# A new order of the blocks in the second cross-attention, and the maxima's scores in another bank

## The chip, the core and the metric

The kernel runs on one core of a Trainium2 chip. The metric is the device time of one execution in microseconds (us), the median of the runs shown. The engines are TensorE (PE, with its weight loads as PEld), VectorE (DVE), ScalarE (ACT), GpSimd (POOL) and SyncE (SP, which issues the DMAs here). Each works through its own queue of instructions in order and waits on semaphores for the others.

## The reference

A stack of four blocks on x, 16 batches of 256 rows by 256 columns, with a context of 16 x 77 rows. The change touches the third, a gated cross-attention with 8 heads of 64:

```python
def L1_xattn(x, context, Wq, Wk, Wv, Wo, bo):      # HEADS = 8, DIM_HEAD = 64
    q, k, v = split_heads(x @ Wq), split_heads(context @ Wk), split_heads(context @ Wv)
    sim = jnp.einsum('bhid,bhjd->bhij', q, k) * 64 ** (-0.5)
    out = jnp.einsum('bhij,bhjd->bhid', jax.nn.softmax(sim, axis=-1), v)
    return merge_heads(out) @ Wo + bo

x = x + tanh(g_xattn[0]) * L0_xattn(layernorm(x), ctx)
x = x + tanh(g_ffn[0])   * L0_ffn(layernorm(x))
x = x + tanh(g_xattn[1]) * L1_xattn(layernorm(x), ctx)
x = x + tanh(g_ffn[1])   * L1_ffn(layernorm(x))
```

## The kernel before

x stays in SBUF as `xres`. The four parts of the reference run one after another. The third is `late_attention`; keys, queries' weights and values were made ready in the second.

**Work of one batch.** `ln`: mean and variance of 256 rows (DVE, then four small operations on POOL). `xn`: ACT normalises. `xt`: PE transposes xn into PSUM bank X0, ACT rounds it (`xt_hi`), DVE takes the rest (`xt_lo`), as every product of full precision is made of three passes (high by high, high by low, low by high). `q0`, `q1`: PE's query projection, 12 matmuls each, into banks T0 and X0; ACT rounds each into `q_hi`, DVE's two subtractions give the rest into `q_both` and raise `q_split`. `qm` (SP): four DMAs move `q_hi` into `q_both` and `q_max`. `mx0` to `mx3`: scores of coarse precision for the row maxima, two matmuls each (L1211), all into the same bank, from which DVE takes each maximum (L1150) before the next may be written. `mt`: PE transposes the maxima into T0 (L1217), ACT copies them in four pieces into the rows of `q_max` (L1072); the count `mt_copied` rises after the second and after the fourth copy. `s0` to `s3`: the scores proper less the maxima, for two heads each, four matmuls (L1234, L1236) alternately into banks S0 and S1; ACT takes the exponent (L1082). A block s(n) waits for the exponent of s(n-2). `p0` to `p3`: probabilities by values, eight matmuls (L1251) into O0, O1 and X1. `norm` (DVE): division by the denominators. `at0`, `at1`: PE transposes the result, half each, both into T1 (L1265); ACT rounds (L1087), DVE subtracts (L1156). `pr0`, `pr1`: output projection, 12 matmuls each, into T1; DVE then adds it to x (block `pr1` of DVE, L1164).

**Order.** It is written out by hand: `PE_SLOT`, `ACT_SLOT`, `DVE_SLOT`, `POOL_SLOT` and `SP_SLOT` each list the blocks that an engine goes through in one slot. The slots are run through by `slots`, with a few written out at either end and a loop of two in the middle. In slot b a block belongs to batch b (`s`, `p`, `norm`), to b + 1 if it is in `FRONT`, to b - 1 if in `BACK`, and to b + 2 if in `PRE`. So a slot of PE makes queries and maxima of the next batch, scores and values of this one, and the projection of the one before.

**Waits around the change.** `q0` waits for `xt_split`; `mx0` waits for the keys, for the first half of `q_split` and for the maximum ahead of it; `mx1` for both halves of `q_hi`; `s0` for `q_split`, for the moved queries (`hi_in`), and s0 and s1 for the first and second count of `mt_copied`. `at1` waits for DVE's `at0`, since both use T1. `xt` waits until DVE has read the last queries out of X0.

Of the kernel before, what the change touches and what calls it, by code (L numbers as in the profile page):

```python
# [20 lines left out]
P = 128  # L21
# [5 lines left out]
S = 77  # L27
# [49 lines left out]
def stacked_attention(nc, env, wqkv, wo, bq, bk, bv, gbias, gate, picks, ctx_t, x_in):  # L77
# [33 lines left out]
    with ctx:  # L111
# [586 lines left out]
        def _(pe):  # L698
# [103 lines left out]

            slots(pe, PE_SLOT, step)

# [36 lines left out]
def late_attention(nc, env, gbias, gate):  # L841
# [8 lines left out]
    HPC = P // d  # L850
    HP = HEADS // 2
    NP = C // 2
    NG = TT * HEADS // 4
# [4 lines left out]
    T0, T1, X0, X1, S0, S1, O0, O1 = banks  # L858
# [10 lines left out]
    with ctx:  # L869
# [3 lines left out]
        def sem(name):  # L873
# [18 lines left out]
        xn = sb("xn", [P, TT, D])  # L892
# [3 lines left out]
        q_hi = sb("q_hi", [P, 2, C, T], F32R)  # L896
# [5 lines left out]
        maxima = sb("maxima", [P, TT, HEADS])  # L902
# [14 lines left out]
        q_ready, q_rounded, q_split = sem("q_ready"), sem("q_rounded"), sem("q_split")  # L917
        mx_scores, mx_taken, mt_ready, mt_copied = (sem(x) for x in (
            "mx_scores", "mx_taken", "mt_ready", "mt_copied"))
# [2 lines left out]
        at_ready, at_rounded, at_split = sem("at_ready"), sem("at_rounded"), sem("at_split")  # L922
        proj_ready, x_updated = sem("proj_ready"), sem("x_updated")

        PE_SLOT = "s0 s1 q0 at0 s2 q1 mx0 p0 mx1 p1 at1 s3 mx2 p2 mx3 p3 mt pr0 xt pr1".split()
        ACT_SLOT = "s0 s1 q0 at0 q1 s2 at1 s3 xn mt xt".split()
        DVE_SLOT = "ln q0 at0 mx0 q1 mx1 mx2 at1 mx3 norm xt pr1".split()
        POOL_SLOT = "ln xb".split()
        SP_SLOT = "qm kb".split()
        PRE = {"ln", "xn", "xt"}  # L930
        FRONT = {"mt", "qm"} | {f"q{n}" for n in range(NP)} | {f"mx{n}" for n in range(NG)}
        BACK = {"pr0", "pr1"} | {f"at{n}" for n in range(NP)}

        def slots(eng, order, step):
# [158 lines left out]
        def _(dve):  # L1093
# [3 lines left out]
            def step(what, b, par):  # L1097
                if what == "norm":

                    dve.wait_ge(outs, (b + 1) * HP)  # L1100
                    for t in range(TT):
                        o = (O0, O1)[t][:, 0:NEAR * DV].rearrange("p (h v) -> p h v", v=DV)
                        dve.reciprocal(rden[:, t, 0:NEAR], o[:, :, d])
                        last = dve.reciprocal(rden[:, t, NEAR:HEADS], out_of(t, NEAR)[:, d:DV])
                    last.then_inc(den_ready, 1)
                    dve.wait_ge(den_ready, b + 1)
                    for t in range(TT):
# [4 lines left out]
                        last = dve.tensor_scalar(a[:, NEAR, :], out_of(t, NEAR)[:, 0:d], rden[:, t, NEAR:HEADS], None,  # L1112
                                                 ALU.mult)
                    last.then_inc(att_ready, 1)
                elif what == "ln":
                    if not isinstance(b, int):
                        dve.sem_inc(passed, 1)
                    for t in range(TT):
                        last = dve.bn_stats(bn[:, t, :], xtile(b, t))
                    last.then_inc(ln_bn, 1)  # L1120
                    dve.wait_ge(ln_bn, b + 1)
                    if not (isinstance(b, int) and b == 0):

                        dve.wait_ge(ln_nmr, b)
                    dve.sem_inc(passed, 1)
                    for t in range(TT):
                        last = dve.bn_aggr(mv[:, t, :], bn[:, t, :])
                    last.then_inc(ln_stats, 1)
                    if isinstance(b, int) and b == 2:
                        dve.wait_ge(g_done, 1)  # L1130
                        dve.tensor_scalar(gb[:], bo_raw[:], tg[:, 0:1], None, ALU.mult).then_inc(gb_ready, 1)
                elif what == "xt":
                    dve.wait_ge(xt_rounded, b + 1)
                    dve.tensor_tensor(xt_lo[:].rearrange("p a b -> p (a b)"), X0[:, :],
                                      xt_hi[:].rearrange("p a b -> p (a b)").bitcast(F32),
                                      ALU.subtract).then_inc(xt_split, 1)
                elif what in ("q0", "q1"):
                    n = int(what[1])
                    dve.wait_ge(q_rounded, b * NP + n + 1)
                    at = slice(2 * n, 2 * n + 2)  # L1140
                    for a in range(HPC):
                        hi = q_hi[own[a], par, at, :].rearrange("p a b -> p (a b)").bitcast(F32)
                        last = dve.tensor_tensor(q_both[a][across[a], par, at, :].rearrange("p a b -> p (a b)"),
                                                 (T0, X0)[n][own[a], :], hi, ALU.subtract)
                    last.then_inc(q_split, 1)
                elif what in ("mx0", "mx1", "mx2", "mx3"):
                    g = int(what[2])
                    t, h0 = g // (NG // TT), 4 * (g % (NG // TT))
                    dve.wait_ge(mx_scores, b * NG + g + 1)
                    dve.tensor_reduce(maxima[:, t, h0:h0 + 4], T0[:, 0:4 * S].rearrange("p (h s) -> p h s", s=S),  # L1150
                                      AX.X, ALU.max).then_inc(mx_taken, 1)
                elif what in ("at0", "at1"):
                    n = int(what[2])
                    dve.wait_ge(at_rounded, b * NP + n + 1)
                    at = slice(2 * n, 2 * n + 2)
                    dve.tensor_tensor(at_lo[:, at, :].rearrange("p a b -> p (a b)"), T1[:, :],  # L1156
                                      at_hi[:, at, :].rearrange("p a b -> p (a b)").bitcast(F32),
                                      ALU.subtract).then_inc(at_split, 1)
                elif what == "pr1":
                    dve.wait_ge(proj_ready, b + 1)  # L1160
                    dve.wait_ge(biased, b + 1)
                    for t in range(TT):
                        x = xtile(b, t)
                        last = dve.scalar_tensor_tensor(out=x, in0=T1[:, t * D:(t + 1) * D], scalar=tg[:, 0:1],  # L1164
                                                        in1=x, op0=ALU.mult, op1=ALU.add)
                    last.then_inc(x_updated, 1)
# [4 lines left out]
        def _(pe):  # L1171
            def step(what, b, par):
                if what == "xt":
                    pe.wait_ge(ln_xn, b + 1)
                    if not (isinstance(b, int) and b == 0):

                        pe.wait_ge(q_split, b * NP)
                    for c in range(DC):
                        for t in range(TT):
                            last = pe.transpose(X0[:, c * T + t * P:c * T + (t + 1) * P],  # L1180
                                                xn[:, t, c * P:(c + 1) * P], ident[:])
                    last.then_inc(xt_ready, 1)
                elif what in ("q0", "q1"):
                    n = int(what[1])
# [4 lines left out]
                    for c in range(2):  # L1189
                        cols = slice((2 * n + c) * P, (2 * n + c + 1) * P)  # L1190
                        for kc in range(DC):
                            last = three_passes(nc, (T0, X0)[n][:, c * T:(c + 1) * T],
                                                w_hi[:, kc, cols], w_lo[:, kc, cols],
                                                xt_hi[:, kc, :], xt_lo[:, kc, :], kc == 0, kc == DC - 1)
                    last.then_inc(q_ready, 1)
                elif what in ("mx0", "mx1", "mx2", "mx3"):
                    g = int(what[2])
                    t, h0 = g // (NG // TT), 4 * (g % (NG // TT))
                    if g == 0:
                        if isinstance(b, int):  # L1200
                            pe.wait_ge(keys_in[par], (b // 2 + 1) * 64 * HPC)
                        else:
                            pe.wait_ge(keys_in[par], (b - par) * 32 * HPC + 64 * HPC)
                        pe.wait_ge(q_split, b * NP + 1)
                    elif g == 1:
                        pe.wait_ge(q_rounded, (b + 1) * NP)
                    if not (isinstance(b, int) and b == 0 and g == 0):
                        pe.wait_ge(mx_taken, b * NG + g)
                    for n in range(h0 // HPC, h0 // HPC + 2):
                        at = (HPC * n - h0) * S  # L1210
                        last = pe.matmul(T0[:, at:at + HPC * S], q_hi[:, par, n, t * P:(t + 1) * P],  # L1211
                                         kz[:, par, n, :, :].rearrange("p a s -> p (a s)"), start=True, stop=True)
                    last.then_inc(mx_scores, 1)
                elif what == "mt":
                    pe.wait_ge(mx_taken, (b + 1) * NG)
                    for t in range(TT):
                        last = pe.transpose(T0[0:HEADS, t * P:(t + 1) * P], maxima[:, t, :], ident[:])  # L1217
                    last.then_inc(mt_ready, 1)
                elif what in ("s0", "s1", "s2", "s3"):
                    n = int(what[1])  # L1220
                    if n == 0:
                        pe.wait_ge(q_split, (b + 1) * NP)
                        if isinstance(b, int):
                            pe.wait_ge(hi_in[par], (b // 2 + 1) * 32 * HPC)
                        else:
                            pe.wait_ge(hi_in[par], (b - par) * 16 * HPC + 32 * HPC)
# [5 lines left out]
                    for a in range(2):  # L1232
# [3 lines left out]
                        last = pe.matmul(out, kb[:, par, a, 1, n, :], q_max[a][:, par, n, :], start=False, stop=True)  # L1236
                    last.then_inc(scores, 1)
                elif what in ("p0", "p1", "p2", "p3"):
                    n = int(what[1])
# [7 lines left out]
                    for a in range(2):  # L1247
                        h = 2 * n + a
                        for t in range(TT):
                            v = values[0:S, bass.ds(b, 1), h, :].rearrange("p o v -> p (o v)")  # L1250
                            last = pe.matmul(out_of(t, h), prob[0:S, n % 2, a, t * P:(t + 1) * P], v,  # L1251
                                             start=True, stop=True)
                    last.then_inc(outs, 1)
                elif what in ("at0", "at1"):
                    n = int(what[2])
# [6 lines left out]
                    for c in range(2):  # L1262
                        for t in range(TT):
                            cols = slice((2 * n + c) * P, (2 * n + c + 1) * P)
                            last = pe.transpose(T1[:, c * T + t * P:c * T + (t + 1) * P], att[:, t, cols],  # L1265
                                                ident[:])
                    last.then_inc(at_ready, 1)
                elif what in ("pr0", "pr1"):
                    t = int(what[2])
# [1354 lines left out]
```

## Time and profile before

| | |
|---|---|
| runs | 1161.52 us median of 3 (1160.97 to 1162.52) |
| the profiled execution, its own time | 1161.52 us |
| its span, first to last instruction | 1159.7 us |
| mean granted clock of PE | 0.922 of full speed |
| busy, share of the span | PE 86%, PEld 75%, DVE 68%, ACT 54%, POOL 21% |

The profile is of one execution, with a record of each instruction's start and length. A matmul's record counts it as busy until its result is whole, so records of matmuls that follow each other overlap; the distance between starts tells how fast PE issues. "Granted clock" 1.00 is 2.4 GHz, 0.50 is 1.2 GHz. The second attention takes the stretch from about 690 to 934 us.

### The profile page before, as it was taken

To read this page: it belongs to the slowest core of one execution; us is meant where nothing else is said; L and a number is where in the kernel's file an instruction comes from. 1 tells how busy PE (TensorE), PEld (TensorE's weight loads), DVE (VectorE), ACT (ScalarE), POOL (GpSimd) and SP (SyncE) were. 2 spreads that over 40 slices of the span, in tenths; PEclk is the share of its full clock that TensorE was granted. 3 is DMA by queue.
4 is the path that set the end of the run, shared out by engine and by line. 5 is a ranking of instruction groups with operands and counts; after the bars stand their busy time and mean duration, and the time that the engine had idled before them with its cause. 6 is when DMAs were issued, how large, how long until landed. Compare 5 with 4: busy or idle time off the path is not lost. (4 is left out here: it accounts for less than half of the span.)

```text
span 1159.7 us, 20553 instructions
## 1 busy us (share of the span) xinstructions
PE 994.4 (86%) x6833; PEld 869.7 (75%) x6833; DVE 794.1 (68%) x1588; ACT 626.9 (54%) x1087; POOL 238.5 (21%) x423
## 2 busy tenths in 40 slices
PE   6489999998569997835699977999999967999998
PEld 5367777776358876635598966999999956888888
DVE  5357888875349988979769725677777548655662
ACT  4156666665368689969656534666556433222220
POOL 4213333321149100000004211112212023111110
PEclk9799999999669999957699997999999978999999
DMA  6735555444033247679513466555556320000101
GB/s 196 220 103 138 135 133 128 121 123 144 17 140 125 93 146 243 228 284 323 190 45 139 141 231 126 117 125 124 116 122 129 77 82 1 19 19 19 36 19 37
DMA packets 102807, 143.60 MB, mean 124 GB/s; under 512 B 42950, under 2 KB 76742, under 8 KB 100438
## 3 DMA queue, kind: packets, MB, share of 16 engines
q1 hardware_dynamic: 102438, 141.67, 42.4%
q0 software_dynamic: 304, 1.10, 0.3%
q8 instruction: 37, 0.61, 0.2%
q14 instruction: 28, 0.23, 0.1%
HBM read 76.30 MB, written 47.13 MB: 106 GB/s over the span
## 5 line engine op out<-in xcount | busy, mean ns | idle before, releaser
L40 PE MATMUL bank<-f_xt_hi,f_w_hi 128*128 128x512 f32 x320 | 131.2, 410 | 18.2 <-DMA f_xt_lo<-x_spill 9.9
L42 PE MATMUL bank<-f_xt_hi,f_w_lo 128*128 128x512 f32 x320 | 127.9, 400 | 0.0
L41 PE MATMUL bank<-f_xt_lo,f_w_hi 128*128 128x512 f32 x320 | 127.7, 399 | 0.0
L2415 ACT ACTIVATE f_h<-bank,f_b 128x512 f32<-128x512 f32 x64 | 43.3, 692 | 130.3 <-PE bank L42 79.9
L594 ACT ACTIVATE a_prob<-bank 77x512 f32<-77x512 f32 x128 | 72.6, 592 | 31.4 <-PE bank L758 30.9
L660 DVE TENSOR_REDUCE a_maxima<-bank 128x4 f32<-128x308 f32 x128 | 60.4, 472 | 41.7 <-PE bank L733 41.4
L40 PEld LDWEIGHTS bank<-f_xt_hi,f_w_hi 128*128 128x128 f32 x320 | 62.0, 194 | 35.2 <-DMA f_xt_lo<-x_spill 12.4
L40 PE MATMUL bank<-f_w_hi,f_h_hi 128*128 128x256 f32 x256 | 72.6, 284 | 6.9 <-DVE xres L2370 6.9
L755 PE MATMUL bank<-a_stack,a_kb 96*77 96x256 f32 x256 | 70.8, 299 | 4.7 <-ACT a_mt L587 4.7
L42 PE MATMUL bank<-f_w_hi,f_h_lo 128*128 128x256 f32 x256 | 72.3, 282 | 0.0
L41 PE MATMUL bank<-f_w_lo,f_h_hi 128*128 128x256 f32 x256 | 72.2, 282 | 0.0
L42 PEld LDWEIGHTS bank<-f_xt_hi,f_w_lo 128*128 128x128 f32 x320 | 61.6, 193 | 14.1
L41 PEld LDWEIGHTS bank<-f_xt_lo,f_w_hi 128*128 128x128 f32 x320 | 62.2, 194 | 12.4
L733 PEld LDWEIGHTS bank<-a_kb,a_stack 96*128 96x128 f32 x256 | 40.0, 196 | 40.9 <-DVE a_maxima L660 28.8
L758 PE MATMUL bank<-a_mt,a_pick 128*77 128x256 f32 x256 | 67.3, 286 | 0.0
L733 PE MATMUL bank<-a_kb,a_stack 96*128 96x156 f32 x256 | 57.7, 308 | 10.6 <-DVE a_maxima L660 4.5
L1251 PE MATMUL bank<-a_values,a_prob 77*128 (+1 forms) x512 | 66.4, 273 | 0.0
L1529 DVE TENSOR_REDUCE f_gmax<-f_hid 128x1 f32<-128x1024 f32 x48 | 55.6, 1212 | 14.0 <-ACT f_hid L1643 13.8
L40 PE MATMUL bank<-a_wo_hi,a_at_hi 128*128 128x256 f32 x192 | 59.8, 312 | 2.8 <-DVE a_at_lo L664 1.4
L1251 PEld LDWEIGHTS bank<-a_values,a_prob 77*128 77x128 f32 x512 | 62.2, 192 | 0.0
L40 PE MATMUL bank<-f_d_hi,f_o_hi 128*128 128x256 f32 x192 | 56.6, 295 | 4.8 <-DVE f_o_lo L1987 4.8
L1778 PE MATMUL bank<-f_blocks,f_mats 128*128 128x128 f32 x192 | 36.7, 370 | 26.0 <-DMA f_mats<-in_low_steps 25.9
(286 smaller groups left out, 3085.1 us busy)
## 6 DMA issues: line engine op xcount, KB each, us to landing
u_spill<-f_ubuf SPq DMA_DIRECT2D x48, 256.0 KB, 2.4
f_uback<-u_spill SPq DMA_DIRECT2D x24, 512.0 KB, 5.8
a_stack<-a_queries SPq DMA_DIRECT2D x16, 512.0 KB, 4.9
a_q_both<-a_q_hi SPq DMA_DIRECT2D x32, 256.0 KB, 4.3
a_q_max<-a_q_hi SPq DMA_DIRECT2D x32, 256.0 KB, 4.9
a_kb<-a_key_spill SPq DMA_DIRECT2D x96, 77.0 KB, 2.5
f_mats<-in_low_steps SPq DMA_DIRECT2D x12, 512.0 KB, 6.6
xres<-in_x SPq DMA_DIRECT2D x16, 256.0 KB, 4.3
```

The lines of the kernel that those rows point to most:

```text
L40: nc.tensor.matmul(out, w_hi, m_hi, start=start, stop=False)
L41: nc.tensor.matmul(out, w_hi, m_lo, start=False, stop=False)
L42: return nc.tensor.matmul(out, w_lo, m_hi, start=False, stop=stop)
L594: act.activation(prob[0:S, n % 4, :, :].rearrange("p a b -> p (a b)"), (S0, S1)[n % 2][0:S, :], ACT.Exp, scale=SCALE).then_inc(probs, 1)
L660: dve.tensor_reduce(maxima[:, t, 4 * k:4 * k + 4], MX[:, 0:4 * SE].rearrange("p (h s) -> p h s", s=SE)[:, :, 0:S], AX.X, ALU.max).then_inc ...
L733: last = pe.matmul(MX[:, 2 * n * SE:2 * (n + 1) * SE], stack[0:ROWS, par, pair, t * P:(t + 1) * P], kb[0:ROWS, par, :, pair, :], start=Tru ...
L755: pe.matmul(out, kb[0:ROWS, par, a, pair, 0:S], stack[0:ROWS, par, pair, :], start=True, stop=False)
L758: last = pe.matmul(out, pick[:, 2 * pair + a, 0:S], mt[:, par, :], start=False, stop=True)
L1251: last = pe.matmul(out_of(t, h), prob[0:S, n % 2, a, t * P:(t + 1) * P], v, start=True, stop=True)
L1529: dve.tensor_reduce(gmax[:, side, m // 2:m // 2 + 1], hid[:, 2 * g:2 * g + 2, f - 1:f + 1, :], AX.XYZ, op).then_inc(g_maxed, 1)
L1778: last = pe.matmul(bank_of[net][t // 4][:, t % 4 * P:(t % 4 + 1) * P], mats[:, n % NM, t, :], blocks[:, net, t, :], start=True, stop=True)
L2415: act.activation(h[:, n % 2, :], hbank[n % 4][:, :], ACT.Gelu, bias=b1[:, n:n + 1]).then_inc(h_ready, 1)
```

## The change

The three queues of `late_attention` get a new order. On PE, `xt` goes from between `pr0` and `pr1` to the head of the next slot (and from `PRE` to `FRONT`, so that it is still of the same batch in the sequence of work). s2 comes directly behind s0 and s1. q0 and q1 stand together, then at0, p0 and p1, and only then mx0, with at1 between mx0 and mx1. pr0 stands ahead of mx3. ACT and DVE follow: `xt` first, q0 and q1 together, at0 behind q1. The scores for the maxima go into bank X0 in place of T0, in both the writer and the reader. With that the waits change: `xt` waits for the last maximum of the batch before, mx0 for both halves of `q_split`, mx1 loses its wait for `q_rounded`, and s0 its wait for `q_split`.

```diff
-        PE_SLOT = "s0 s1 q0 at0 s2 q1 mx0 p0 mx1 p1 at1 s3 mx2 p2 mx3 p3 mt pr0 xt pr1".split()
-        ACT_SLOT = "s0 s1 q0 at0 q1 s2 at1 s3 xn mt xt".split()
-        DVE_SLOT = "ln q0 at0 mx0 q1 mx1 mx2 at1 mx3 norm xt pr1".split()
+        PE_SLOT = "xt s0 s1 s2 q0 q1 at0 p0 p1 mx0 at1 mx1 p2 s3 mx2 pr0 mx3 p3 mt pr1".split()
+        ACT_SLOT = "xt s0 s1 q0 q1 at0 s2 at1 xn s3 mt".split()
+        DVE_SLOT = "xt ln q0 q1 at0 mx0 mx1 at1 mx2 mx3 norm pr1".split()
         POOL_SLOT = "ln xb".split()
         SP_SLOT = "qm kb".split()
-        PRE = {"ln", "xn", "xt"}
-        FRONT = {"mt", "qm"} | {f"q{n}" for n in range(NP)} | {f"mx{n}" for n in range(NG)}
+        PRE = {"ln", "xn"}
+        FRONT = {"xt", "mt", "qm"} | {f"q{n}" for n in range(NP)} | {f"mx{n}" for n in range(NG)}
...
-                    dve.tensor_reduce(maxima[:, t, h0:h0 + 4], T0[:, 0:4 * S].rearrange("p (h s) -> p h s", s=S),
+                    dve.tensor_reduce(maxima[:, t, h0:h0 + 4], X0[:, 0:4 * S].rearrange("p (h s) -> p h s", s=S),
...
-                        pe.wait_ge(q_split, b * NP)
+                        pe.wait_ge(mx_taken, b * NG)
...
-                        pe.wait_ge(q_split, b * NP + 1)
-                    elif g == 1:
-                        pe.wait_ge(q_rounded, (b + 1) * NP)
+                        pe.wait_ge(q_split, (b + 1) * NP)
...
-                        last = pe.matmul(T0[:, at:at + HPC * S], q_hi[:, par, n, t * P:(t + 1) * P],
+                        last = pe.matmul(X0[:, at:at + HPC * S], q_hi[:, par, n, t * P:(t + 1) * P],
...
-                        pe.wait_ge(q_split, (b + 1) * NP)
```

## Rows read from the trace of the kernel before

**Rows 1.** The page's first line.
```profile
span 1159.7 us, 20553 instructions
```

**Rows 2.** Busy time by stretch: stretch, its length, each engine, granted clock, DMA.
```profile
795.00:810.00 15.00, 15.00 (x133) 14.97 (x132) 11.68 (x30) 9.31 (x17) 2.63 (x6) 1.00 0.57 122
```

**Rows 3.** PE in order of time, block starts of one slot: start, length, instruction.
```profile
791.23 0.38 PE L1217 MATMUL bank<-ident,a_maxima 128*8 128x128 f32 x2
...
792.87 0.60 PE L1180 MATMUL bank<-ident,a_xn 128*128 128x128 f32 x4
793.22 0.36 PE L40 MATMUL bank<-a_wo_hi,a_at_hi 128*128 128x256 f32 x1
...
794.70 0.28 PE L1234 MATMUL bank<-a_q_both,a_kb 128*77 128x256 f32 x1
...
795.64 0.28 PE L40 MATMUL bank<-a_xt_hi,a_wq_hi 128*128 128x256 f32 x1
...
797.06 0.60 PE L1265 MATMUL bank<-ident,a_att 128*128 128x128 f32 x4
797.42 0.36 PE L1234 MATMUL bank<-a_q_both,a_kb 128*77 128x256 f32 x1
...
797.97 0.28 PE L40 MATMUL bank<-a_xt_hi,a_wq_hi 128*128 128x256 f32 x1
...
799.40 0.39 PE L1211 MATMUL bank<-a_kz,a_q_hi 128*128 128x154 f32 x2
799.63 1.04 PE L1251 MATMUL bank<-a_values,a_prob 77*128 x8
800.48 0.43 PE L1211 MATMUL bank<-a_kz,a_q_hi 128*128 128x154 f32 x2
...
804.72 0.38 PE L1217 MATMUL bank<-ident,a_maxima 128*8 128x128 f32 x2
```

**Rows 4.** PE in order of time, `mt` of slots 0, 1 and 14.
```profile
722.44 0.38 PE L1217 MATMUL bank<-ident,a_maxima 128*8 128x128 f32 x2
...
736.89 0.38 PE L1217 MATMUL bank<-ident,a_maxima 128*8 128x128 f32 x2
...
912.95 0.38 PE L1217 MATMUL bank<-ident,a_maxima 128*8 128x128 f32 x2
```

**Rows 5.** PE in order of time, the pause in slot 1 (idle time in brackets).
```profile
725.26 0.49 PE L1234 MATMUL bank<-a_q_both,a_kb 128*77 128x256 f32 x1 [2.00 <-ACT a_q_max L1072]
```

**Rows 6.** ACT in order of time, the same slot as rows 3.
```profile
791.65 2.40 ACT L1072 ACTIVATE a_q_max<-bank 8x256 fp32r<-8x256 f32 x4 [0.81 <-PE bank L1217]
793.95 0.57 ACT L1057 ACTIVATE a_xt_hi<-bank 128x512 fp32r<-128x512 f32 x1
795.45 1.08 ACT L1082 ACTIVATE a_prob<-bank 77x512 f32<-77x512 f32 x2 [0.92 <-PE bank L1236]
797.26 0.60 ACT L1061 ACTIVATE a_q_hi<-bank 128x512 fp32r<-128x512 f32 x1 [0.74 <-PE bank L42]
```

**Rows 7.** DVE in order of time, the same slot.
```profile
794.56 0.69 DVE L1134 TENSOR_TENSOR a_xt_lo<-bank,a_xt_hi 128x512 fp32r<-128x512 f32 x1 [1.18 <-ACT a_xt_hi L1057]
...
797.89 1.39 DVE L1143 TENSOR_TENSOR a_q_both<-bank,a_q_hi 64x512 fp32r<-64x512 f32 x2 [0.77 <-ACT a_q_hi L1061]
799.32 0.69 DVE L1156 TENSOR_TENSOR a_at_lo<-bank,a_at_hi 128x512 fp32r<-128x512 f32 x1
799.93 0.47 DVE L1150 TENSOR_REDUCE a_maxima<-bank 128x4 f32<-128x308 f32 x1
```

**Rows 8.** DVE in order of time, the last maxima of the stage's first slot.
```profile
705.99 0.48 DVE L1150 TENSOR_REDUCE a_maxima<-bank 128x4 f32<-128x308 f32 x1 [0.80 <-PE bank L1211]
707.27 0.48 DVE L1150 TENSOR_REDUCE a_maxima<-bank 128x4 f32<-128x308 f32 x1 [0.80 <-PE bank L1211]
```

**Rows 9.** Busy time by stretch, in the first attention stage.
```profile
180.00:190.00 10.00, 9.42 (x81) 6.95 (x82) 7.67 (x21) 6.10 (x13) 3.31 (x8) 1.00 0.75 189
```

**Rows 10.** PE in order of time, one pause of that stretch.
```profile
183.62 0.34 PE L755 MATMUL bank<-a_stack,a_kb 96*77 96x256 f32 x1 [0.32 <-ACT a_mt L587]
```

## The prediction

> **What bounds the kernel now.** The diff touches one stage only, the second attention, so I first looked up its place. The profiled execution spans 1159.7 us [rows 1]; the stage begins at about 690 us and its last block is behind 930. Second view: the busy time by stretch, where the reader should compare PE's busy time with the stretch's length. From 795 to 810 us PE is busy for 15.00 of 15.00 us at a clock of 1.00, while DVE has 11.68 and ACT 9.31 [rows 2]. A busy PE may still issue slowly, so the third view is PE's instructions in order of time over one slot. There the reader should look at starts, not durations: every block starts as soon as the one ahead of it is issued, and twelve matmuls take 1.42 us, 0.12 apart [rows 3]. `mt` follows `mt` after 13.49 us there, and 176.06/13 = 13.54 us on average over the 13 slots between 736.89 and 912.95 us [rows 4]. So in the steady slots nothing waits in front of PE: the period is its work. An order of the same instructions cannot take anything from it; it can only uncover a wait. The only slack is at the stage's beginning, where the slot that ends at 736.89 took 14.45 us, with PE idle for 2.00 us before the scores [rows 4, 5].
>
> **The change part by part.** It adds and removes no instruction of PE, ACT, DVE, POOL or SP; it takes one wait instruction away, merges others, writes the maxima's scores into X0 in place of T0, and reorders three queues. The question is whether each block still comes later than what it needs. I walk through one slot of the new order with the block lengths of the old one, in us from the start of `mt`, everything measured as difference of starts [rows 3]: `mt` and a projection 1.64, `xt` 0.35, score block 0.47 (0.55 behind transposes), q block 1.42, `at` 0.36, maxima's scores 0.24, value block 0.88 (0.85 in the row shown), projection 1.48. Latency between engines: ACT starts 0.04 after PE's last matmul ends, DVE 0.03 after ACT ends [rows 6, 7]; for the way back to PE I take 0.05 (an estimate from the same sizes; with 0 each of the pauses below is 0.05 shorter, with 0.1 longer).
>
> Step 1, s1 waits for ACT's copies of the maxima. `mt` is at 0, ACT starts its four copies at 0.42 and is done at 2.82 (791.65 and 2.40, against 791.23) [rows 3, 6]. Before, two projections and `xt` stood between `mt` and s0, which came at 3.47 (794.70), so the copies were hidden. After, pr1 ends at 1.64, `xt` at 1.99, s0 (which needs only the first, short pair of copies) at 2.54. s1 needs the last copy: 2.87. Pause 0.33.
>
> Step 2, s2 waits for ACT's exponent of s0, as both use bank S0. Before, q0 (1.42) and at0 stood between. After, s2 comes directly behind s1. On ACT `xt` now stands ahead of s0's exponent: its rounding starts as the copies end, 2.72 (they overlap by 0.10, as 793.95 shows), the exponent one ACT pitch of 0.50 later, 3.22, and ends 0.58 later, 3.80 [rows 6]. s1 was issued by 3.42, so s2 waits until 3.85. Pause 0.43. It restarts like a block behind transposes, 0.55, and ends at 4.40. DVE's half of `xt` ends near 4.0, so q0 doesn't wait: q0 to 5.82, q1 to 7.25, at0 to 7.61, p0 and p1 to 9.37.
>
> Step 3, mx0 now waits for the whole q_split, since it writes the bank of q1. q1's results are whole at 7.41, ACT rounds from 7.45 to 8.05 (0.60), DVE's two subtractions take 8.08 to 9.47 (1.39) [rows 6, 7], mx0 goes at 9.52. Pause 0.15. Before, mx0 wrote T0 and ran while DVE was at q1.
>
> Step 4, at1 and mx1. DVE's queue is q1, at0, mx0: at0's subtraction ends 0.69 after q1's, 10.16 [rows 7]. at1 needs it, since both use bank T1, and mx0's scores are issued at 9.76: pause 0.45. at1 is issued by 10.60. DVE reduces mx0 from 10.13 to 10.61 (0.48), mx1 goes at 10.66: pause 0.06. Before, a value block of 0.88 stood behind each of mx0 and mx1. p2 then goes to 11.80, s3 12.27, mx2 12.51, pr0 14.00 (at1's subtraction is done near 12.3), mx3 14.24, p3 15.12, and `mt` starts anew. s3's exponent and mx3's reduction (1.0 us of cover behind each, or more) come in time.
>
> The new period is 15.12 against 13.54 us: **+1.58 a slot**, and 13 such slots give +20.5 us. POOL and SP keep their order. From q1 to the next s0, the cover of the moves of the queries, it was 13.54 - 8.17 + 3.47 = 8.8 us and becomes 15.12 + 1.99 - 7.25 = 9.9; the keys' loads, which wait for s3, have from 12.3 to 15.12 + 9.5, 12.3 us, where they had 13.54 + 8.17 - 10.8 = 10.9. So no transfer gets later than it can be. What is queued behind the waiting at1 and mx1 on PE (p2, s3, mx2) is waited for by ACT and DVE, which have slack.
>
> The ends. In the first slot of the stage four maximum rounds follow q1 in place of three: one round more, 1.28 us (705.99 to 707.27) [rows 8]. In slot 0 the blocks at1 and pr0 that should cover mx1 and mx3 don't exist yet; I put +1.1 (estimate; bounds 0 and two whole rounds, 2.6). In the slot from 722.44, the old order spent 14.45 us: work without the two projections 13.54 - 2.96 = 10.6, the pause 2.0 [rows 5], and the rest, 1.9, I put down to PE's lower clock behind that pause. The new order has pr0 in this slot, and pauses anew ahead of s0 and s1 until the same copies are done at 2.87: 15.12 + 1.9 = 17.0, +2.6 (bounds: +0.7 with the clock kept, +4). In the last slots a projection (1.5) leaves the tail behind the last `mt` and pauses of the same sum enter it: 0, within 1. **Sum** 20.5 + 1.3 + 1.1 + 2.6 = 25.5 us on the span of 1159.7. The profiled run took 1161.52 us, which is the median of the runs too, so the forecast is 1161.5 + 25.5 = **1187**.
>
> The clock is the term that could be largest. The first attention stage has PE busy for 9.42 of 10 us at a granted clock of 1.00 [rows 9], though there are pauses in it, such as one that reads 0.32 us ahead of its scores [rows 10]; the new order's pauses are of that size, so I price the clock at nothing in steady slots. The Trainium skill, "TensorE: Matmul & The Clock Gate", section "A second HAM failure mode: psum-queue depth-cycling", tells of a kernel in which short idles between groups of matmuls made the clock swing between its levels. By that rule the steady slots would pay for the clock as well; here rows 9 speak against it.
>
> **The rivals.** *The clock falls in every slot.* Mechanism: 1.4 us of pauses in a slot, two of them within 1.5 us, bring PE to 1.2 GHz for a part of each, as behind the 2.00 us pause [rows 5]. Price 1.9 us a slot by that one, 13 x 1.9 = 25 more: 1212; partly, 1194 to 1212. Against it: rows 9. This is the result the skill's section named above would give.
>
> *Only ACT's pauses stay.* Steps 3 and 4 hang on DVE finishing q1 and at0 in sequence; if PE's blocks before mx0 take a little longer than their rows, or at0's split is through early, 0.66 of the 1.42 us vanish. 1.58 - 0.6 = 0.98 a slot, 12.7, and about 4 for the beginning: 1178. For it: step 3 is a race of 0.15 us. Against it: DVE's durations don't depend on the order.
>
> *Faster.* The beginning's pause of 2.00 us and its low clock go, since s0 to s2 now stand together and pr0 comes early: at most 2.0 + 1.9 us, 1157.6. It decides only if the steady slots pause for less than 3.9/13 = 0.3 us each, that is if all of steps 1, 2 and 4 are hidden, which the copies' end at 2.82 alone excludes unless they get shorter. *No effect*, within 0.2% (2.3 us; about what a measurement of this kernel can tell from no change), needs the same with a pause below 0.2 us a slot.
>
> **How the numbers follow.** The four pauses with the clock kept 0.62 (1181 to 1194), only ACT's pauses or otherwise fewer 0.20 (1166 to 1181), the clock falling again and again 0.11 (1194 to 1212), no effect 0.03, faster 0.04. The likeliest gives 1187. A range from 1170 to 1200 holds the first, most of the second and the first part of the third, about 0.8. Faster 0.04, same 0.03, slower 0.93.
>
> **What would show it.** `mt` to `mt` 15.1 us in the steady slots. PE idle ahead of the score matmuls, released once by ACT's copies of the maxima and once by the exponent; PE idle ahead of at1, released by DVE's at0 subtraction; hardly any ahead of mx1. The view counts a matmul as busy for 0.28 us where the next can start after 0.12, so each idle time reads some 0.16 us less than the pause and the smallest vanish. Clock 1.00 from 740 us on. The forecast is wrong if the period stays below 14.2 (a pause hidden by something I placed too late) or the clock in the steady slots is below 0.95.

## The result, and the profile after

The changed kernel takes 1189.47 us (median of 4 runs, 1188.65 to 1190.76) against 1161.62 of before: a ratio of 1.0241, 95% interval 1.0223 to 1.0257, so 28 us more (26 to 30). The forecast was 1187, in a range of 1170 to 1200. The direction and the size came out, the size in part by luck: one part of the sum, the clock in the steady slots, was missed by 6.4 us and slot 0 by 1.75, while the pauses had been put 2.2 too high and the stage began 2.3 earlier.

First the page: the span against [rows 1]. PE's busy time, 994.4 us before, rises by 17.1 us with the same number of instructions, and the span by 28.7. So 11.6 us of the new time are read as time in which PE stands still. The rest is in the lengths of its records: a record reads longer at the lower clock (0.41 us for one of 0.28), and it hides about 0.16 us of each pause behind it.

```profile
span 1188.4 us, 20534 instructions
PE 1011.5 (85%) x6833; PEld 878.2 (74%) x6833; DVE 795.6 (67%) x1588; ACT 627.2 (53%) x1087; POOL 238.7 (20%) x423
```

The stretches answer to [rows 2]. The reader should see two things: PE is busy for 14.2 of 15 us, where it was for all of them, and in one stretch of two shown here the granted clock is below 1.00.

```profile
795.00:810.00 15.00, 14.27 (x121) 13.51 (x119) 10.28 (x26) 8.20 (x15) 2.82 (x8) 1.00 0.51 112
810.00:825.00 15.00, 14.18 (x107) 13.45 (x106) 9.45 (x24) 7.63 (x14) 1.06 (x4) 0.89 0.51 112
```

PE in order of time, the block starts of one slot at full clock, against [rows 3]:

```profile
787.65 0.38 PE L1215 MATMUL bank<-ident,a_maxima 128*8 128x128 f32 x2
...
789.25 0.60 PE L1180 MATMUL bank<-ident,a_xn 128*128 128x128 f32 x4
789.61 0.36 PE L1231 MATMUL bank<-a_q_both,a_kb 128*77 128x256 f32 x1
...
790.52 0.34 PE L1231 MATMUL bank<-a_q_both,a_kb 128*77 128x256 f32 x1 [0.20 <-ACT a_q_max L1072]
...
791.48 0.34 PE L1231 MATMUL bank<-a_q_both,a_kb 128*77 128x256 f32 x1 [0.26 <-ACT a_prob L1082]
...
794.86 0.60 PE L1262 MATMUL bank<-ident,a_att 128*128 128x128 f32 x4
795.29 1.90 PE L1248 MATMUL bank<-a_values,a_prob 77*128 x16
797.13 0.45 PE L1209 MATMUL bank<-a_kz,a_q_hi 128*128 128x154 f32 x2
797.86 0.66 PE L1262 MATMUL bank<-ident,a_att 128*128 128x128 f32 x4 [0.28 <-DVE a_at_lo L1156]
798.27 0.43 PE L1209 MATMUL bank<-a_kz,a_q_hi 128*128 128x154 f32 x2
...
801.54 0.34 PE L1209 MATMUL bank<-a_kz,a_q_hi 128*128 128x154 f32 x2
801.72 1.04 PE L1248 MATMUL bank<-a_values,a_prob 77*128 x8
802.60 0.38 PE L1215 MATMUL bank<-ident,a_maxima 128*8 128x128 f32 x2
```

From `mt` to `mt` it takes 14.95 us where it took 13.54 on average. The three pauses of size are marked by the profile itself: ahead of s1 by ACT's copies, ahead of s2 by ACT's exponent, ahead of at1 by DVE's subtraction. On ACT and DVE, against [rows 6, 7], the chain behind them can be read off: copies to 790.47, `xt` at 790.37, exponents from 790.85, and on DVE q's four subtractions in a row, then at0.

```profile
788.07 2.40 ACT L1072 ACTIVATE a_q_max<-bank 8x256 fp32r<-8x256 f32 x4 [2.28 <-PE bank L1215]
790.37 0.57 ACT L1057 ACTIVATE a_xt_hi<-bank 128x512 fp32r<-128x512 f32 x1
790.85 1.05 ACT L1082 ACTIVATE a_prob<-bank 77x512 f32<-77x512 f32 x2
```

```profile
794.27 2.81 DVE L1143 TENSOR_TENSOR a_q_both<-bank,a_q_hi 64x512 fp32r<-64x512 f32 x4 [1.51 <-ACT a_q_hi L1061]
797.11 0.69 DVE L1156 TENSOR_TENSOR a_at_lo<-bank,a_at_hi 128x512 fp32r<-128x512 f32 x1
797.72 0.47 DVE L1150 TENSOR_REDUCE a_maxima<-bank 128x4 f32<-128x308 f32 x1
```

The second part is the clock. Of the 13 steady slots nine take 14.91 to 14.98 us and four take 16.55. In these PE in order of time shows the following: a pause ahead of at1 that reads 0.36, and from p2 on matmuls 0.21 us apart in place of 0.12, until 817.57. The last line shown is of the next slot but one, for comparison.

```profile
812.89 0.63 PE L1262 MATMUL bank<-ident,a_att 128*128 128x128 f32 x4 [0.36 <-DVE a_at_lo L1156]
...
814.52 0.48 PE L1231 MATMUL bank<-a_q_both,a_kb 128*77 128x256 f32 x1
814.79 0.41 PE L1233 MATMUL bank<-a_q_max,a_kb 128*77 128x256 f32 x1
815.01 0.41 PE L1231 MATMUL bank<-a_q_both,a_kb 128*77 128x256 f32 x1
...
817.57 0.33 PE L42 MATMUL bank<-a_wo_hi,a_at_lo 128*128 128x256 f32 x1
817.74 0.28 PE L40 MATMUL bank<-a_wo_hi,a_at_hi 128*128 128x256 f32 x1
...
844.40 0.63 PE L1262 MATMUL bank<-ident,a_att 128*128 128x128 f32 x4 [0.36 <-DVE a_at_lo L1156]
```

So PE goes to its lower level, 1.2 GHz, for some 3.4 us in every fourth slot, and pays 1.6 us each time. The pause ahead of at1 has two lengths: it reads 0.27 or 0.28 in five of the 13 steady slots and 0.35 to 0.37 in eight, mostly in turn. From start to start that is a pause of 0.49 or of 0.57 us. All four falls come in slots with the longer one, but four slots with it, such as the one at 844.40, keep the full clock.

### The profile page after: what moved, and what is told of

Read it like the earlier page. It is cut to its first block and busy times, and to the rows that moved or that the text cites. A ratio compares the mean times of both kernels' runs of the same rounds, so it can differ in the third digit from the quotient of the medians.

```text
span 1188.4 us, 20534 instructions
## 1 busy us (share of the span) xinstructions
PE 1011.5 (85%) x6833; PEld 878.2 (74%) x6833; DVE 795.6 (67%) x1588; ACT 627.2 (53%) x1087; POOL 238.7 (20%) x423
## 5 line engine op out<-in xcount | busy, mean ns | idle before, releaser
L755 PE MATMUL bank<-a_stack,a_kb 96*77 96x256 f32 x256 | 73.9, 309 | 4.7 <-ACT a_mt L587 4.7
L758 PE MATMUL bank<-a_mt,a_pick 128*77 128x256 f32 x256 | 70.0, 295 | 0.0
L1143 DVE TENSOR_TENSOR a_q_both<-bank,a_q_hi 64x512 fp32r<-64x512 f32 x64 | 44.1, 689 | 31.0 <-ACT a_q_hi L1061 30.1
L1072 ACT ACTIVATE a_q_max<-bank 8x256 fp32r<-8x256 f32 (+1 forms) x64 | 37.6, 587 | 44.7 <-PE bank L1215 43.9
```

The costliest lines, as they stand in the source:

```text
L755: pe.matmul(out, kb[0:ROWS, par, a, pair, 0:S], stack[0:ROWS, par, pair, :], start=True, stop=False)
L758: last = pe.matmul(out, pick[:, 2 * pair + a, 0:S], mt[:, par, :], start=False, stop=True)
```

## The experiments

All are read in the same way: the median, the ratio to the kernel before on the same chip, and the distance of `mt` to `mt` in the 13 steady slots, with those that are longer by 1 us or more counted apart (there PE shows the lower clock).

| kernel | median us | ratio (95%) | usual slot, us | slots that are longer |
|---|---|---|---|---|
| before | 1161.6 | | 13.54 | 0 |
| changed | 1189.5 | 1.0241 (1.0223 to 1.0257) | 14.95 | 4, 16.55 each |
| order_only | 1196.8 | 1.033 (1.0288 to 1.0371) | 14.95 | 6, 15.98 to 18.28 |
| bank_only | 1270.0 | 1.0933 (1.089 to 1.0977) | none | 13, 20.7 to 21.0 |
| head_alone | 1174.2 | 1.0138 (1.0104 to 1.0173) | 14.47 | 0 |
| head_undone | 1201.7 | 1.0355 (1.0316 to 1.0393) | 15.28 | 4, 16.8 to 18.5 |
| copies_split | 1199.3 | 1.0335 (1.0273 to 1.0398) | 15.33 | 3, 16.8 to 16.9 |
| pr0_back | 1183.6 | 1.0194 (1.0132 to 1.0256) | 15.07 | 0 |
| one_pause | 1213.6 | 1.0425 (1.0356 to 1.0494) | 14.49, once | 12, 16.5 to 18.4 |
| spread | 1181.7 | 1.0181 (1.0125 to 1.0236) | 14.40 | 0 |
| early_moves | 1160.6 | 0.9986 (0.9958 to 1.0014) | 13.5 | 0 |

### The order alone, and the bank alone

order_only has the three new queues and the new `PRE` and `FRONT`, with the scores in T0 and the waits of before. bank_only has the scores in X0 and the new waits, with PE's and ACT's queues of before; on DVE:

```diff
-DVE_SLOT = "ln q0 at0 mx0 q1 mx1 mx2 at1 mx3 norm xt pr1"
+DVE_SLOT = "ln q0 at0 q1 mx0 mx1 mx2 at1 mx3 norm xt pr1"
```

> The new order of all three queues, with the maxima's scores left in bank T0 and the old waits. Theory A (the pauses come from the order; the bank adds only mx0's wait for DVE's half of q1, which p0 and p1 nearly cover): the period stays within 0.15 us of the changed kernel's 14.95, total 1186 to 1190. Rival B (the bank is what costs, by the longer wait): period near 13.9, total below 1175.

> The scores in X0 with the changed kernel's waits, the order of before; on DVE mx0 stands behind q1, since it would wait for itself otherwise. Theory A: mx0 comes straight behind q1 on PE and waits for ACT's rounding and DVE's two subtractions, 2.27 us a slot by the rows of before; 13 slots give 29, total about 1193 with the clock kept. If a pause of that length also costs the clock in each slot, as behind the pause in the slot from 722 us of before, 1.9 more in each: up to 1218. Rival (the bank itself costs nothing in any order): 1161 to 1165.

order_only's usual slot is 14.95 us, the changed kernel's to the hundredth: the pauses come from the order, and the bank adds nothing to the usual slot in that order, since at0, p0 and p1 now stand between q1 and mx0. The total missed its range of 1186 to 1190. The clock falls four times in both kernels, but in order_only the first three falls last 7 to 10 us each, where those of the changed kernel last 3.4, so that six slots are longer. Its pause ahead of at1 reads 0.42 and 0.52 where the changed kernel's reads 0.28 and 0.36; whether that is the reason was not tested. The first of the long falls, by stretch:

```profile
753.00:764.00 11.00, 11.00 (x58) 10.91 (x57) 4.33 (x13) 4.50 (x8) 0.00 (x0) 0.53 0.59 124
```

In bank_only PE, in order of time, shows the pause that I had worked out, and then what I had only allowed for as the worse case: matmuls at 1.2 GHz over the end of the slot and the start of the next.

```profile
846.07 0.45 PE L1209 MATMUL bank<-a_kz,a_q_hi 128*128 128x154 f32 x2 [2.11 <-DVE a_q_both L1143]
...
849.02 1.06 PE L1262 MATMUL bank<-ident,a_att 128*128 128x128 f32 x4
```

20.8 us less 13.54 is 7.3: 2.3 for the pause, 5.0 for the clock, which is at the lower level for some 10 us of each slot. That is dearer than the 1.9 I took from the one slot of before, and the total, 1270, lies far above my upper figure of 1218. The new bank needs the new order; each half of the change alone is worse than both together.

### The head of the slot, put in and taken out

head_alone, from the kernel before (ACT and DVE alike):

```diff
-PE_SLOT = "s0 s1 q0 at0 s2 q1 mx0 p0 mx1 p1 at1 s3 mx2 p2 mx3 p3 mt pr0 xt pr1"
+PE_SLOT = "xt s0 s1 s2 q0 at0 q1 mx0 p0 mx1 p1 at1 s3 mx2 p2 mx3 p3 mt pr0 pr1"
```

head_undone, from the changed kernel (ACT and DVE alike):

```diff
-PE_SLOT = "xt s0 s1 s2 q0 q1 at0 p0 p1 mx0 at1 mx1 p2 s3 mx2 pr0 mx3 p3 mt pr1"
+PE_SLOT = "s0 s1 q0 s2 q1 at0 p0 p1 mx0 at1 mx1 p2 s3 mx2 pr0 mx3 p3 mt xt pr1"
```

> From the kernel before: xt at the head of the slot and s2 behind s1, the rest of its order, the bank and pr0 behind mt as before. Theory A: only s2's pause, until the exponent of s0, near 0.35 us: period 13.9 to 14.0, 13 slots give 5 to 6, total 1166 to 1169; with one short pause in a slot the clock stays at 1.00. If any pause at all brings the clock down every few slots, 1.6 us for each such slot come on top, 3 or 4 of them: 1172 to 1175.

> From the changed kernel: xt back between mt and pr1, and s2 behind q0, on all engines. Theory A: s2's pause of 0.4 us goes, but q0 now waits for DVE's half of xt, which hangs behind ACT's copies, until about 4.07 us after mt; s1's, at1's and mx1's pauses stay. Period near 14.7, 0.2 to 0.3 below the changed kernel, total 1183 to 1188. Rival (xt at the head of the slot and s2 are the whole loss): period near 14.0, total below 1175.

Both missed by 0.5 to 0.6 us a slot, and both totals lie above their ranges. The traces say why. In head_alone s2's pause is there, and a second one that I had not seen:

```profile
799.91 0.34 PE L1234 MATMUL bank<-a_q_both,a_kb 128*77 128x256 f32 x1 [0.29 <-ACT a_prob L1082]
...
804.15 0.45 PE L1211 MATMUL bank<-a_kz,a_q_hi 128*128 128x154 f32 x2 [0.23 <-DVE a_q_both L1143]
```

s2 had stood between q0 and q1 and so also covered DVE's subtractions of q0, for which mx0 waits. Moving it uncovers two waits, 0.45 and 0.39 us. In head_undone s2's pause does go, but `xt` hangs behind ACT's copies and q0 waits for it, until 4.16 us after `mt` where I had said 4.07. By that figure alone q0 pauses for more than the 0.42 us that s2's pause had cost, so my period of 14.7 was a wrong sum and not a wait that I had missed:

```profile
800.52 0.38 PE L40 MATMUL bank<-a_xt_hi,a_wq_hi 128*128 128x256 f32 x1 [0.59 <-DVE a_xt_lo L1134]
```

In the changed kernel s2 stands in that time. The head is thus 0.93 us a slot by itself in the old order, and undoing it in the new one gives nothing back. The rival that made the head the whole loss falls, as the bank's did with order_only. head_alone loses 0.9 us a slot in two pauses, and its clock reads 1.00 in each of the ten stretches from 745 to 895 us.

### Is s1's pause a loss of its own?

```diff
-for c0, c1 in ((0, 1), (1, C)):
+for c0, c1 in ((0, 1), (1, 2), (2, C)):
```

s0, s1 and s2 wait for the first, second and third count of the batch.

> From the changed kernel: ACT's copies of the maxima in six pieces, so that s1 needs only the first four of them (done near 1.75 us after mt) and s2 the rest. Theory A (s1's and s2's pauses hang on one chain, copies, then xt, then the exponent of s0 on ACT): s1's pause of 0.36 us goes, but the two more pieces make ACT some 0.26 us later, so s2 waits longer by all of that: period 15.1 to 15.3 without a fall of the clock, against 14.95, total 1188 to 1196. Rival B (each pause is a loss of its own): period 14.6, total below 1186.

Theory A: in order of time s1 follows s0 with no pause, and s2 waits for all of it.

```profile
799.99 0.35 PE L1231 MATMUL bank<-a_q_both,a_kb 128*77 128x256 f32 x1 [1.00 <-ACT a_prob L1082]
```

The usual slot is 15.33 us, 0.38 more than the changed kernel's: ACT is later by the two extra pieces (2.75 in place of 2.40 us), and what s1 no longer waits, s2 does. The total, 1199.3, lies above the range of 1188 to 1196, as three slots are longer by the clock. s1's and s2's pauses are one chain on ACT, seen at two places.

### pr0's place

```diff
-PE_SLOT = "xt s0 s1 s2 q0 q1 at0 p0 p1 mx0 at1 mx1 p2 s3 mx2 pr0 mx3 p3 mt pr1"
+PE_SLOT = "xt s0 s1 s2 q0 q1 at0 p0 p1 mx0 at1 mx1 s3 mx2 p2 mx3 p3 mt pr0 pr1"
```

> From the changed kernel: pr0 back behind mt, s3 ahead of mx2 and p2 between mx2 and mx3. Theory A: s1's pause goes, s2's stays near 0.35 us, at1's near 0.45; mx2 has only s3 as cover and pauses for some 0.35: period near 14.8, total 1182 to 1188. Rival (pr0's place is worth nothing): 14.95. As for the clock: four pauses as before, so it should fall in some slots still, and each such slot is longer by 1.6 or a multiple of it.

s1's pause goes and others come: in order of time mx2 starts 0.39 us after s3's last matmul in place of 0.12 (795.34 to 795.73), and p3, at 797.21, comes 0.35 after mx3, by my reading for s3's exponent. The usual slot is 15.07 us, on the other side of 14.95 than I said: in an order as tight as this a block that covers one wait is taken from another. Yet the total is below the changed kernel's, as no slot falls to the lower clock (the intervals of the two ratios overlap, so the totals alone don't prove it). My guess that it would fall in some slots was wrong. The pause ahead of at1 reads 0.28 and 0.36 in turn here too, so the longer of the two is not enough for a fall.

```profile
795.34 0.28 PE L1233 MATMUL bank<-a_q_max,a_kb 128*77 128x256 f32 x1
795.73 0.45 PE L1209 MATMUL bank<-a_kz,a_q_hi 128*128 128x154 f32 x2
...
796.86 0.43 PE L1209 MATMUL bank<-a_kz,a_q_hi 128*128 128x154 f32 x2
797.21 1.10 PE L1248 MATMUL bank<-a_values,a_prob 77*128 x8
...
809.50 0.63 PE L1262 MATMUL bank<-ident,a_att 128*128 128x128 f32 x4 [0.36 <-DVE a_at_lo L1156]
```

### What brings the clock down: one pause, or as much time in three

Both have the scores in X0. one_pause, against the kernel before:

```diff
-PE_SLOT = "s0 s1 q0 at0 s2 q1 mx0 p0 mx1 p1 at1 s3 mx2 p2 mx3 p3 mt pr0 xt pr1"
+PE_SLOT = "s0 s1 q0 s2 q1 at0 p0 mx0 p1 mx1 at1 s3 mx2 p2 mx3 p3 mt pr0 xt pr1"
```

spread, against one_pause:

```diff
-PE_SLOT = "s0 s1 q0 s2 q1 at0 p0 mx0 p1 mx1 at1 s3 mx2 p2 mx3 p3 mt pr0 xt pr1"
+PE_SLOT = "s0 s1 q0 s2 q1 at0 p0 p1 mx0 s3 mx1 at1 mx2 p2 mx3 p3 mt pr0 xt pr1"
```

On ACT and DVE q1 stands ahead of at0 in both kernels, and on ACT spread also has s3 ahead of at1.

> The order of before with q1, at0, p0 ahead of mx0 and the scores in X0: by the rows, DVE's subtractions are done 2.27 us after q1, and at0 and p0 cover 1.3 of it, so there is one pause of about 0.95 us in a slot and no other: period near 14.5 if the clock stays, total 1172 to 1176. Clock, theory C (it falls by how much PE stands still in a stretch, so 0.95 in one place is as harmless as 0.83 in two was): no slots longer by 1.6. Rival D (a single pause near 1 us is enough to bring it down): several slots longer by 1.6 or more, total above 1180.

> The kernel of the single pause near 1 us, with p1 also ahead of mx0 and s3 and at1 between the maxima, so that about the same time is lost in three short pauses (mx0 0.1, mx1 0.3 to 0.4, mx2 0.5) in place of one of 1.07. Theory E (the clock falls by the length of a single pause, or by how it falls in time, not by the sum over a slot): period 14.4 to 14.7 and no slot longer by 1.6 or more, total 1170 to 1176. Rival C (the sum over the slot decides): the slots are as long as in the kernel of the single pause, 16.6 to 18.4 us, total above 1200.

Here the same blocks stand in nearly the same order. In one_pause, PE in order of time, there is the one pause of about 1 us (idle 0.83 to 0.91 as the view counts). Behind the first one shown PE keeps its full clock, behind the second it goes to 1.2 GHz, for some 10 us, over `mt` and into the next slot, so that both slots are longer:

```profile
780.47 0.45 PE L1209 MATMUL bank<-a_kz,a_q_hi 128*128 128x154 f32 x2 [0.91 <-DVE a_q_both L1143]
...
794.97 0.45 PE L1209 MATMUL bank<-a_kz,a_q_hi 128*128 128x154 f32 x2 [0.83 <-DVE a_q_both L1143]
...
796.75 0.53 PE L1231 MATMUL bank<-a_q_both,a_kb 128*77 128x256 f32 x1
797.08 0.41 PE L1233 MATMUL bank<-a_q_max,a_kb 128*77 128x256 f32 x1
797.29 0.41 PE L1231 MATMUL bank<-a_q_both,a_kb 128*77 128x256 f32 x1
```

The busy time by stretch shows it for 796 to 804 us, 0.60 and 0.50 of full clock:

```profile
792.00:796.00 4.00, 3.17 (x29) 3.03 (x28) 3.43 (x6) 1.68 (x3) 1.63 (x4) 1.00 0.32 67
796.00:800.00 4.00, 4.00 (x25) 4.00 (x24) 1.58 (x4) 2.17 (x4) 0.00 (x0) 0.60 0.91 207
800.00:804.00 4.00, 4.00 (x20) 3.92 (x20) 2.33 (x9) 1.42 (x3) 0.00 (x0) 0.50 0.50 106
```

In spread the time is lost at three places. By the starts of one slot mx0 comes 0.16 us, mx1 0.27 and mx2 0.37 later than PE could have issued it. Each of the 13 slots is 14.37 to 14.43 us long, at a clock of 1.00:

```profile
790.00:805.00 15.00, 14.75 (x125) 14.11 (x124) 10.72 (x26) 8.35 (x15) 2.66 (x6) 1.00 0.54 115
```

```profile
796.78 0.45 PE L1209 MATMUL bank<-a_kz,a_q_hi 128*128 128x154 f32 x2
...
797.42 0.28 PE L1233 MATMUL bank<-a_q_max,a_kb 128*77 128x256 f32 x1
...
797.81 0.45 PE L1209 MATMUL bank<-a_kz,a_q_hi 128*128 128x154 f32 x2
798.10 0.61 PE L1262 MATMUL bank<-ident,a_att 128*128 128x128 f32 x4
...
798.83 0.45 PE L1209 MATMUL bank<-a_kz,a_q_hi 128*128 128x154 f32 x2
```

The usual slots are alike, 14.49 and 14.40, so the sum of the pauses is too; in the one twelve of 13 slots lose 2 to 4 us more, by seven falls that mostly reach over two slots, and in the other none does. Theory C, by which the sum of a slot decides, falls. Spread's total, 1181.7, still lies above its range of 1170 to 1176: its steady slots are as expected, but slots 0 and 1 take 4.5 us more than before. Theory E stands between these two. It doesn't explain all: in one_pause the longer of the two pauses shown is the one without a fall; copies_split pauses for 1.2 to 1.3 us in one place and only three slots of 13 are longer; the changed kernel, with no pause above 0.6 us, has four; pr0_back, with pauses as long and a larger sum of them, has none. What decides whether a given pause brings the clock down stays open.

### An attempt at the beginning of the stage

```diff
+                    if n == 1 and isinstance(b, int) and b < 2:
...
+                        for q in (q_both[1], q_max[1]):
+                            act.dma_start(q[own[1], par, :, :].bitcast(F32),
+                                          q_hi[own[1], par, :, :].bitcast(F32)).then_inc(hi_in[par], 16)
```

SP issues only the other two for these batches.

> From the kernel before: for batches 0 and 1 alone, two of the four moves of the queries are issued by ACT, so that they land some 1.5 us earlier and s0 of the first two slots doesn't wait for them. Theory: s0 of slot 1 starts near 723.9 in place of 725.26, s1 waits for ACT's copies as before, and the slot is shorter by 0.5 us, by 2.4 if the clock stays up: total 1158 to 1161 against 1161.6. Rival (s0 of slot 1 waits for ACT's copies, as the trace's row says): no change, 1161 to 1162.

No difference that can be told, 0.9986 (0.9958 to 1.0014). Slot 1 is 14.16 us long against 14.45. s0 comes 2.22 us after `mt` in place of 2.82, less than half of the gain that I had expected, and PE in order of time shows that s0 still waits for a move, not for the copies:

```profile
720.39 0.34 PE L1241 MATMUL bank<-a_q_both,a_kb 128*77 128x256 f32 x1 [1.40 <-DMA a_q_max<-a_q_hi]
```

## Why the forecast came out, step by step

**The bound.** Right: PE had no idle time to give in the steady slots, and no kernel here has a usual slot below 13.5 us.

**Steps 1, 2 and 4.** Their places, releasers and sizes were as worked out. From `mt`, forecast and measured: s0 1.99 and 1.96 us, s1 2.87 and 2.87, s2 3.85 and 3.83, at1 10.21 and 10.21, mx1 10.66 and 10.62. copies_split shows that steps 1 and 2 are one chain. **Step 3**, the pause ahead of mx0, had been given 0.15 us; mx0 came at 9.48 where I had 9.52, and since at0 takes 0.43 us ahead of a value block and not 0.36, PE was issuing until 9.40 (7.64 and two value blocks), so 0.08 was left of it.

**The period.** 15.12 forecast, 14.95 measured; 0.17 too long, all behind mx2: mx3 at 13.89 in place of 14.00, p3 0.18 behind it in place of 0.24, `mt` 0.88 later. The steady slots' own term is thus 13 x 1.41 = 18.3 us, not 20.5.

**The clock in the steady slots.** This step failed, and with it the sign "1.00 from 740 us on": over the 13 steady slots the granted clock is 0.97. I priced it at nothing since the first attention, at 9.42 of 10 us busy, runs at 1.00 [rows 9, 10]. Every fourth slot lost 1.6 us, 6.4 in all, where the sum had nothing. The rival "the clock falls in every slot" was right in kind and too strong. The comparison with the first attention was of the wrong thing, the busy share: one_pause and spread have the same usual slot, and twelve slots of 13 are longer by the clock in the one and none in the other. Which pauses bring the clock down stays open. The Trainium skill, "TensorE: Matmul & The Clock Gate", section "A second HAM failure mode: psum-queue depth-cycling", says that short idles between groups of matmuls can make the clock swing; the four slots agree with it, and spread, with its three short idles a slot and a clock of 1.00, doesn't.

**The ends.** One maximum round more in the first slot: 1.3 forecast; its `mt` came 14.40 us after the stage's first transpose against 13.15, 1.25. Slot 1: 2.6 forecast, 16.95 less 14.45 is 2.5. Its reason was only partly right, though: in before I took the row's releaser, ACT's copies [rows 5], for the cause; early_moves shows s0 of that slot waiting for a move of the queries. In the changed kernel s0 of slot 1 starts 1.56 us after `mt`, behind the same copies, where it took 2.82 before, so the copies that s0 needs were not what held it. Slot 0: 1.1 forecast, 17.49 less 14.64 is 2.85, above my bound of 2.6. The two uncovered rounds were there, and behind the second the clock fell, from about 722 to 732 us. The tail: 0 forecast, 13.46 against 13.58 us from the last `mt` to the last at0.

**The sum.** 24.7 + 1.25 + 2.85 + 2.5 - 0.1 = 31.2 us where I had 25.5. The stage began 2.3 us earlier in the profiled execution after than in that before, in parts that the change doesn't touch, which leaves 28.9; the spans differ by 28.7. From equal starts the sum was 5.7 us short: 6.4 for the clock and 1.75 for slot 0, less 2.2 for the period and 0.25 for the rest.

**The rivals.** "Only ACT's pauses stay" (1178): at1's pause is in every slot, so no. "Faster" and "no effect": no slot came near.

## What to carry to other kernels

When an engine is busy for the whole of every slot, a new order of its blocks can only lose; walk through one slot with the old block lengths and look for each block whether what it needs is still early enough, and for what a moved block had been covering besides its neighbour. Price a new pause twice, as idle time and as a possible fall of TensorE's clock: at 13.5 us of work a slot, a pause of 2.3 us cost 5.0 more by the clock, one of about 1 us 2 to 4 more in nearly every slot, and nearly the same time in three short pauses nothing. If a pause can't be covered, try to break it up, though four shorter pauses still brought falls in the changed kernel, and read the clock by stretch of a few us rather than trust another stage's.

## What the runs showed of the hardware

The clock's fall is not set by how busy PE is over a slot: at the same usual slot, 14.4 to 14.5 us, it lengthened twelve slots of 13 with one pause of about 1 us in each, and none with three shorter ones. It can come in a regular pattern, here in every fourth slot at the same place, 16.55 us against 14.95, so that a look at one slot misses it. Nor does the length of one pause settle it: a pause that reads 0.36 ahead of at1 is followed by a fall in four slots of eight in the changed kernel, and in none of eight in pr0_back.
